# A new order of all engines' stages in a two-layer graph attention kernel

### What does this kernel compute?

```python
def _gat(inp, adj_mask, W, a):
    h = jnp.matmul(inp, W)
    F_ = h.shape[-1]
    f1 = jnp.matmul(h, a[:F_, 0])
    f2 = jnp.matmul(h, a[F_:, 0])
    e = jax.nn.leaky_relu(f1[:, :, None] + f2[:, None, :], ALPHA)
    if adj_mask is not None:
        e = jnp.where(adj_mask[None, :, :] > 0, e, NEG_INF)
    att = jax.nn.softmax(e, axis=2)
    h_prime = jnp.einsum('bij,bjf->bif', att, h)
    return jax.nn.elu(h_prime)
...
out = jax.nn.relu(jnp.matmul(x, mlp1_w) + mlp1_b)      # 256 -> 512
residual = out
out = _gat(jax.nn.relu(out), None, W_fc, a_fc)         # no mask
out = jax.nn.elu(out) + residual
out = jax.nn.relu(jnp.matmul(out, mlp2_w) + mlp2_b)    # 512 -> 256
residual = out
out = _gat(jax.nn.relu(out), adj, W_hand, a_hand)      # masked
out = jax.nn.elu(out) + residual
return layernorm(x + jax.nn.relu(out))
```

### What was edited?

Weights and biases are loaded from ScalarE's queue, and SyncE's queue begins with x. The second layer's weights and the masks, which were loaded and prepared behind the first body, are loaded inside it (`late_loads`) and prepared on VectorE behind batch 0's ranks (`late_weights`). The order of the stages in every engine's body is new, and some stages move across the border between two bodies. ScalarE also does one exponential of a single column ahead of its first body. The diff, cut (in SyncE's, TensorE's, VectorE's and ScalarE's bodies only parts are shown):

```diff
@@ SyncE
+            def late_loads(b):
+                if b != 0:
+                    return
+                sp.dma_start(flat(ahs), ah.partition_broadcast(P)).then_inc(S["ld_ah"], 16)
+                w.wait_ge(S["wa_done"], 2 * KH)
+                sp.dma_start(w2s, w2.rearrange("(k p) n -> p k n", p=P)).then_inc(S["ld_w2"], 16)
...
+                for t in range(NT):
+                    sp.dma_start(adjs[t], adj[t * P:(t + 1) * P, :]).then_inc(S["ld_adj"], 16)
             def body(i):
-                store_carry(i + 2)
                 store_out(i, 2)
...
+                load_x(i + 4, 3)
+                late_loads(i + 4)
                 store_v(i + 3, 1)
...
                 load_totals(i + 3)
+                store_carry(i + 3)
@@ TensorE
             def body(i):
-                mlp1(i + 3, 2, 0)
-                mlp1(i + 3, 2, 1)
-                p_transpose(i + 1, 0, 0)
-                proj1(i + 3, 2, 0)
-                p_transpose(i + 1, 0, 1)
                 proj1(i + 3, 2, 1)
                 p_transpose(i + 1, 1, 0)
                 proj1(i + 3, 3, 0)
                 p_transpose(i + 1, 1, 1)
                 agg(i + 1, 0)
...
                 proj1(i + 4, 1, 1)
+                mlp1(i + 4, 2, 0)
+                mlp1(i + 4, 2, 1)
                 carry(i + 3)
+                p_transpose(i + 2, 0, 0)
+                proj1(i + 4, 2, 0)
+                p_transpose(i + 2, 0, 1)
@@ VectorE
+            def late_weights(b):
+                if b != 0:
+                    return
+                w.wait_ge(S["ld_w2"], 16)
+                split(w2h[:, :, :], w2l[:, :, :], w2s, 5)
...
+                for t in range(NT):
+                    w.wait_ge(S["ld_adj"], 16 * NT)
+                    dve.tensor_scalar(noD[:, t, :], adjs[t], 0, None, ALU.is_le).then_inc(S["noD_done"], 1)
+                w.wait_ge(S["noD_done"], NT)
             def body(i):
-                logits(i + 1, 0)
-                logits(i + 1, 1)
...
+                elu2(i + 1, 0)
+                norm_in(i + 1, 0)
                 gather_sum(i + 2, 0)
-                logits(i + 1, 3)
+                p_copy(i + 1, 2)
                 gather_sum(i + 2, 1)
                 elu1(i + 2, 0)
                 gather_sum(i + 2, 2)
...
                 places(i + 3)
+                late_weights(i + 3)
...
+                logits(i + 2, 0)
+                logits(i + 2, 1)
+                o1_evac(i + 4, 2)
                 norm_out(i + 1, 2)
@@ ScalarE
             def body(i):
-                carry_evac(i + 2)
-                h1_evac_b(i + 3, 1)
-                attend(i + 1, 0)
...
                 g2_copy(i + 2)
+                h1_evac_b(i + 4, 1)
+                o1_evac(i + 4, 2)
+                attend(i + 2, 0)
+                carry_evac(i + 3)
+                p_copy(i + 2, 0)
+                attend(i + 2, 1)
+                o1_high(i + 4, 2)
+
+            act.dma_start(w1f[:, :, :], w1.rearrange("(k p) n -> p k n", p=P)).then_inc(S["ld_w0"], 16)
+            act.dma_start(wfs, wf.rearrange("(k p) n -> p k n", p=P)).then_inc(S["ld_w1"], 16)
...
+            act.activation(sg[:, 0:1], one1[:, :], ACT.Exp)
@@ GpSimd
             def body(i):
-                gather(i + 2, 1)
-                gather(i + 2, 2)
+                rstd(i, 3)
                 gather_carry(i + 2, 0)
                 gather_carry(i + 2, 1)
-                gather(i + 2, 3)
                 gather_carry(i + 2, 2)
                 gather_carry(i + 2, 3)
                 gather(i + 2, 4)
+                gather(i + 2, 5)
+                gather(i + 2, 6)
                 gather_carry(i + 2, 4)
-                gather(i + 2, 5)
+                gather(i + 2, 7)
                 gather_carry(i + 2, 5)
-                gather(i + 2, 6)
                 gather_carry(i + 2, 6)
-                gather(i + 2, 7)
+                rstd(i + 1, 0)
                 gather_carry(i + 2, 7)
                 all_max(i + 3)
-                rstd(i + 1, 0)
+                rstd(i + 1, 1)
                 scatter(i + 3, 0)
...
-                rstd(i + 1, 1)
                 rstd(i + 1, 2)
-                rstd(i + 1, 3)
                 gather(i + 3, 0)
+                gather(i + 3, 1)
+                gather(i + 3, 2)
+                gather(i + 3, 3)
```

More of the change, by code:

```diff
@@ L289, in body @@
                 store_v(i + 3, 6)
+                store_v(i + 3, 7)
                 store_u(i + 3, 6)
-                store_v(i + 3, 7)
                 store_u(i + 3, 7)
                 load_totals(i + 3)
[L295 to L299, removed]
+                store_carry(i + 3)
             for i in range(-4, B):
                 body(i)
[L302 to L311, removed]
             for c in range(2):
@@ L511, in body @@
                 agg(i + 1, 0)
+                mlp1(i + 3, 3, 0)
+                proj1(i + 3, 3, 1)
                 p_transpose(i + 1, 2, 0)
-                proj1(i + 3, 3, 1)
-                mlp1(i + 3, 3, 0)
+                proj1(i + 3, 4, 0)
                 p_transpose(i + 1, 2, 1)
+                agg(i + 1, 1)
+                g_transpose(i + 2, 0)
+                p_transpose(i + 1, 3, 0)
                 mlp1(i + 3, 3, 1)
-                g_transpose(i + 2, 0)
-                agg(i + 1, 1)
                 g_transpose(i + 2, 1)
-                proj1(i + 3, 4, 0)
+                proj1(i + 3, 5, 0)
+                proj1(i + 3, 4, 1)
+                p_transpose(i + 1, 3, 1)
+                agg(i + 1, 2)
                 g_transpose(i + 2, 2)
[L522 to L525, removed]
+                proj1(i + 3, 5, 1)
+                p_transpose(i + 1, 4, 0)
                 g_transpose(i + 2, 3)
-                agg(i + 1, 2)
-                p_transpose(i + 1, 4, 0)
-                proj1(i + 3, 5, 1)
                 proj1(i + 3, 6, 0)
+                p_transpose(i + 1, 4, 1)
+                proj1(i + 3, 6, 1)
+                proj1(i + 3, 7, 0)
                 mlp2(i + 2, 0)
+                agg(i + 1, 3)
+                p_transpose(i + 1, 5, 0)
                 g_transpose(i + 2, 4)
-                proj1(i + 3, 6, 1)
-                p_transpose(i + 1, 4, 1)
+                proj1(i + 3, 7, 1)
                 g_transpose(i + 2, 5)
-                proj1(i + 3, 7, 0)
-                agg(i + 1, 3)
+                mlp2(i + 2, 1)
+                p_transpose(i + 1, 5, 1)
+                agg(i + 1, 4)
                 g_transpose(i + 2, 6)
-                proj1(i + 3, 7, 1)
                 g_transpose(i + 2, 7)
-                mlp2(i + 2, 1)
                 f2_spread(i + 3)
                 mlp2(i + 2, 2)
-                agg(i + 1, 4)
+                agg(i + 1, 5)
                 below(i + 3, 0)
-                p_transpose(i + 1, 5, 0)
                 below(i + 3, 1)
@@ L564, in body @@
                 p_transpose(i + 1, 7, 1)
-                mlp2(i + 2, 3)
+                mlp1(i + 4, 1, 0)
+                proj2(i + 2, 0)
                 agg(i + 1, 7)
+                mlp1(i + 4, 1, 1)
                 proj1(i + 4, 0, 0)
-                proj1(i + 4, 0, 1)
+                proj2(i + 2, 1)
+                proj2(i + 2, 2)
                 sums_v(i + 3, 0)
                 sums_u(i + 3, 0)
-                proj2(i + 2, 0)
+                proj2(i + 2, 3)
                 sums_v(i + 3, 1)
                 sums_u(i + 3, 1)
-                proj2(i + 2, 1)
+                proj2(i + 2, 4)
                 sums_v(i + 3, 2)
                 sums_u(i + 3, 2)
-                proj2(i + 2, 2)
+                proj2(i + 2, 5)
                 sums_v(i + 3, 3)
                 sums_u(i + 3, 3)
-                proj2(i + 2, 3)
+                proj2(i + 2, 6)
                 sums_v(i + 3, 4)
                 sums_u(i + 3, 4)
-                proj2(i + 2, 4)
+                proj1(i + 4, 0, 1)
                 sums_v(i + 3, 5)
-                proj2(i + 2, 5)
                 sums_u(i + 3, 5)
+                proj2(i + 2, 7)
                 sums_v(i + 3, 6)
-                proj2(i + 2, 6)
                 sums_u(i + 3, 6)
-                proj2(i + 2, 7)
                 sums_v(i + 3, 7)
@@ L823, in norm_out, with split, attention_columns @@
                         .then_inc(S["o_done"], 1)
+            def split(hi, lo, src, parts):
+                dve.tensor_copy(hi, src).then_inc(S["wh_done"], 1)
+                w.wait_ge(S["wh_done"], parts)
+                dve.tensor_tensor(lo, src, f(hi), ALU.subtract).then_inc(S["wl_done"], 1)
+            def attention_columns(src, row, K, junk, done):
+                for k in range(K):
+                    for a in range(2):
+                        w.wait_ge(S["wa_done"], done)
+                        dve.tensor_tensor_reduce(junk, src[:, k, :], row[:, a, :], 1.0, 0.0, ALU.mult,
+                                                 ALU.add, wa[:, k, a:a + 1]).then_inc(S["wa_done"], 1)
+                        done += 1
+                w.wait_ge(S["wa_done"], done)
+            def late_weights(b):
```

(127 more changed lines are left out.)

117 lines of the change are left out of this document (41 added, 76 removed).

### What does the profiler show before the change?

How to read it: one execution, slowest core, us unless ns; L and a number is a source line. 1 busy time by engine, 2 the same in 40 slices (tenths; PEclk the granted TensorE clock), 3 DMA queues, 4 the chain that set the end, 5 groups by cost and what they waited for, 6 DMA issues and landing times.

```text
span 2352.6 us, 36943 instructions
## 1 busy us (share of the span) xinstructions
PE 1944.4 (83%) x11968; PEld 1717.9 (73%) x11968; DVE 1574.5 (67%) x3498; ACT 1449.3 (62%) x2689; POOL 585.9 (25%) x573
## 2 busy tenths in 40 slices
PE   4676989798988989898898979989897988877675
PEld 4665878777877878787787778778787877776554
DVE  4434767675866767586677758677775867776655
ACT  1545766575766657576666657666665766765543
POOL 0132222223222222323222222322223232222200
PEclk8777989998989989899999999999998999988788
DMA  4363637356363745636273564637266463726510
GB/s 148 122 164 117 183 85 219 87 200 144 131 169 79 222 90 203 141 131 179 86 218 78 205 140 149 163 88 227 64 206 139 158 160 99 203 69 202 117 36 28
DMA packets 142836, 332.29 MB, mean 141 GB/s; under 512 B 16147, under 2 KB 33299, under 8 KB 142645
## 3 DMA queue, kind: packets, MB, share of 16 engines
q0 software_dynamic: 47104, 169.11, 28.8%
q1 hardware_dynamic: 95540, 160.82, 20.3%
HBM read 210.51 MB, written 119.35 MB: 140 GB/s over the span
## 4 chain that ended last, share of the span: by engine, by line
DMA 39%; PE 19%; DVE 13%; issue 12%; ACT 9%; POOL 6%; SPq 1%; POOLq 1%; ACTq 0%; DVEq 0%
DMA got<-sums,idx 21%; POOL got L1324 6%; DMA got<-carries,idx 5%; PE pair L497 5%; DMA carries<-share 4%; DMA sums<-share 4%; PE pair L338 2%; PE pair L460 2%; ACT signs L1049 2%; DVE xm L771 2%; PE pair L417 2%; DVE xb L609 1%; DMA vb<-in_x 1%; PE pair L384 1%; PE pair L320 1%
## 5 line engine op out<-in xcount | busy, mean ns | idle before, releaser
L497 PE MATMUL pair<-h,pt 128*128 128x256 f32 x2048 | 484.0, 390 | 0.0
L497 PEld LDWEIGHTS pair<-h,pt 128*128 128x128 f32 x2048 | 393.6, 198 | 54.0
L1324 POOL DMA_INDIRECT got<-carries,idx x128 | 218.1, 1704 | 604.7 <-DMA got<-sums,idx 329.9
L320 PE MATMUL pair<-wfh,o1h 128*128 128x258 f32 x1024 | 325.1, 317 | 40.2 <-issue 23.9
L720 DVE SCALAR_TENSOR_TENSOR got<-got,bc 128x516 f32<-128x516 f32 x128 | 96.8, 756 | 366.8 <-DMA got<-carries,idx 366.6
L1095 ACT ACTIVATE share<-got,one,rz 128x512 f32<-128x512 f32 x128 | 104.1, 814 | 362.5 <-DVE rz L723 362.5
L322 PE MATMUL pair<-wfh,o1l 128*128 128x258 f32 x1024 | 307.0, 300 | 0.0
L321 PE MATMUL pair<-wfl,o1h 128*128 128x258 f32 x1024 | 306.7, 300 | 0.0
L338 PE MATMUL pair<-xf,w1f 128*128 128x256 f32 x1024 | 290.0, 438 | 18.7 <-DMA xf<-in_xT 12.4
L338 PEld LDWEIGHTS pair<-xf,w1f 128*128 128x128 f32 x1024 | 217.6, 221 | 61.8 <-issue 28.6
L320 PEld LDWEIGHTS pair<-wfh,o1h 128*128 128x128 f32 x1024 | 211.2, 206 | 45.1 <-issue 44.2
(11 more groups left out here) (134 smaller groups left out, 4482.1 us busy)
## 6 DMA issues: line engine op xcount, KB each, us to landing
sums<-share SPq DMA_DIRECT2D x256, 258.0 KB, 2.3
rows<-sorted_rows SPq DMA_DIRECT2D x128, 258.0 KB, 4.5
xf<-in_xT SPq DMA_DIRECT2D x64, 256.0 KB, 4.9
vb<-in_x SPq DMA_DIRECT2D x64, 256.0 KB, 3.8
out<-vb SPq DMA_DIRECT2D x64, 256.0 KB, 3.3
sorted_rows<-rows,idx POOLq DMA_INDIRECT x128, 3.8
got<-sums,idx POOLq DMA_INDIRECT x128, 5.7
got<-carries,idx POOLq DMA_INDIRECT x128, 6.4
```

Source lines behind the costliest of these rows:

```text
L320: nc.tensor.matmul(dst, ah_, bh_, start=start, stop=False)
L497: mm = nc.tensor.matmul(bank[7][:, 0:O], pt[:, s, (c % 4) * P:(c % 4 + 1) * P], h2[:, c, 0:O], start=c == 0, stop=c == NT - 1)
L1324: pool.indirect_dma_start(got[:, n % SG, :], None, tab_c, bass.IndirectOffsetOnAxis(ap=idx3[:, 2, t:t + 1], axis=0), compute_op=ALU.add)\
```

### How fast was the old version?

| | |
|---|---|
| median of 3 runs | 2346.69 us (2346.48 to 2352.01) |
| the profiled execution | 2354.34 us, span 2352.6 us, granted TensorE clock 0.905 |
| TensorE matmul busy | 1944.4 us, 83% |
| VectorE busy | 1574.5 us, 67% |
| ScalarE busy | 1449.3 us, 62% |
| GpSimd busy | 585.9 us, 25% |
| chain that ended last | DMA 39%, PE 19%, DVE 13%, issue 12%, ACT 9%, POOL 6% |

### What was predicted before the run?

The prediction took TensorE's 117.6 us of work per period as the limit unless the clock rises. Periods, start and tail summed as 2346.7 - 120 - 12 - 10 = 2205 us, range 2110 to 2320 us.

### Faster or slower?

New time over old: 0.8837, so faster.

The changed kernel takes 2078.88 us (median of 4 runs, 2070.53 to 2082.3), the kernel before 2349.35 us beside it: a ratio of 0.8837, 95% interval 0.8797 to 0.8877.

What follows compares the result with a forecast made beforehand.

Steps and rivals of the forecast that it cites:

- the gather phase: From first carry gather to last tile's sum, 53 us, where TensorE's waiting sits; the new gather order should take some 15 us.
- a gain of half the idle time, 8 us a period: In each period TensorE waits about 17 us; half counted as recovered, 8 us, 15 times 8 = 120 us.
- the start: Before batch 0's ranks, the 12.3 us adjacency load and 4.3 us mask pass leave the way; counted as 12 us.
- TensorE's 117.6 us as the limit of a period: TensorE's busy time in a 135.0 us period; no arithmetic goes away, so it stays the limit unless the clock rises.
- gathers 0 to 3 ahead of the carries: Gathers of sums issued before the carry gathers; with 4 to 6 together, some 15 us off the 53 us.
- stages "put ahead of the gather phase": The attention's first transposes, logits and exponentials and more first MLP moved earlier, giving TensorE work in that phase; no separate size.
- The tail: After the last period, the shorter gather chain was to give perhaps 10 us.
- The rival: VectorE's first gathered sum behind an aggregation's result, stages waiting crosswise: period 137 us, kernel 2365 us; chance of slower 0.14.

### Why the time fell further than predicted

**The main cause.** GpSimd issued, for tiles 4 to 7, each gather of sums only when the carry gather of the tile before had been issued, and that one stood 4 to 6 us, mostly for a landing: four rounds of 6 to 9 us. With gathers 4, 5 and 6 issued together and 7 ahead of the carry gather of tile 5, and nothing else changed in the kernel before, it took 2160.16 us, 0.9189 of it; with the whole new gather order alone 2161.05 us. Put back in the changed kernel, the old gather order cost 168 us of the 270. The chain from a batch's first carry gather to its last became 34 us in place of 49. In the kernel with the gather order alone, TensorE's wait for the ELU of the gathered tiles fell from 112.2 to 4.1 us; its idle time fell by 116 us in all, and it was busy 78 us less for the same matmuls, at a clock of 0.937 in place of 0.905.

**Right: where the time lay.** The prediction put the gain on the gather phase, about 15 us off a chain of 53 us from the first carry gather to the last tile's sum (its rows began at the second carry gather, two microseconds behind), and on TensorE's idle time there. Counted so, the chain fell by 11.6 us, from 55.8 to 44.2 us on the mean of the batches; only to the last carry gather's issue was it 15 us. The carry gathers landed later, 9.1 us behind their issue in place of 6.4, which is about the difference.

**Wrong: a gain of half the idle time, 8 us a period.** The prediction took the 17 us of a period in which TensorE stood idle and counted half of them as gained; no measurement stood behind the half. The period fell by 17.3 us, and 15 periods gave 259 us, not 120: 12.3 us of a period are idle time, which fell from 17.4 to 5.1 us, and 4.8 us are the clock (next paragraph).

More than half of the idle time went because two parts of the change act on it. The gather order shortens the wait for the ELU of the gathered tiles, by 108 us in all in the kernel before and by 122 us in the changed one. The other engines' orders shorten the waits for the attention's exponentials and copies (85.4 to 24.1 us) and for the totals of the sorted blocks (31.1 to 6.0 us), and some smaller ones. The waits are not independent: with the old gather order in the changed kernel the wait for the ELU grew from 112.2 to 206.5 us (with the new one 84.9 us are left of it), and the kernel still took only 2246.69 us, 110 us under the kernel before, of which the start alone gave 17. The separate gains, 195 us for the gather order and 110 us for the rest, add up to 305 us, 35 more than the whole.

**Wrong: TensorE's 117.6 us as the limit of a period.** The prediction held that figure fixed "unless the clock rises", and reckoned nothing for it. The clock rose from 0.90 to 0.97 in a period, and the same matmuls took 4.8 us less; over the whole execution TensorE was busy 93 us less, a third of the 284 us by which the span fell. Idle time and clock belong together. The carry matmuls wait for the totals; when a quarter of the first MLP was put back behind them in the changed kernel, TensorE stood 3.8 us, and then its 16 matmuls of that quarter took 6.21 us in place of 3.61. Its granted clock was 1.00 up to the end of that wait, 0.67 in the carry matmuls, 0.50 (1.2 GHz) in the first half of the 6.21 us, and 1.00 (2.4 GHz) again behind them. That one exchange of two stages cost 50 us. The Trainium skill, in "TensorE: Matmul & The Clock Gate", section "HAM oscillation — how this bites in real kernels", says that matmuls behind a wait for DMA start at the lower clock; this trace agrees, with the 0.67 and 0.50, and those 6.21 and 3.61 us.

**Wrong in detail: gathers 0 to 3 ahead of the carries.** They were counted as part of the 15 us. Gathers 0 to 2 stood ahead of them before as well, and gather 3 moved alone gave 24 us, 2327.03 us: gather 4 had to wait for tile 0's buffer all the same, and came 14.4 us behind the first carry gather in place of 15.9.

**Misread: stages "put ahead of the gather phase".** In the diff, transposes, logits and exponentials leave one body's beginning for the end of the body before. As an engine runs its bodies one behind the other, crossing that border alone changes nothing in its order: on TensorE the first transposes stand behind the carry matmuls as before. Of the stages at that border, what moved ahead of the carry matmuls there was the first MLP's third quarter, and that was worth the 50 us above. On ScalarE the first exponential did come ahead of the evacuation of the carries, and on VectorE the first logits ahead of two output stages; what these gave was not measured by itself.

**The head and the tail.** The start was put at 12 us; alone it brought batch 0's first carry gather 16.6 us sooner, and the kernel to 2339.23 us, while the whole change kept 9.6 us in the head. In the changed kernel's chain, signs, an evacuation and the places of the gathers (VectorE's `starts`) lie there between the masks and the sums; which of them costs the 7 us between the two was not separated. The tail was put at 10 us and gave 15.

**The rival didn't come.** The prediction's way to a slower kernel was that the first gathered sum, which stands behind an aggregation's result on VectorE now, would wait for it. It began 7.6 us behind the first carry gather, 7.9 us before (means of the batches), and the period is 118.3 us and not 137.

The wait of a carry gather for its own tile's landing stayed in every kernel; the Trainium skill, in "DMA: Bandwidth & Descriptors", section "Rules for kernel authors", says that an accumulating DMA beside another access of the same bytes must wait for the earlier DMA's semaphore. No run here shows what happens without it.

What stays open is which moves shortened the wait on the attention: the orders of TensorE, VectorE, ScalarE and SyncE's transfers hang together, and apart from that quarter of the first MLP they were not taken apart.

### What carries over to other kernels?

Where an in-order queue issues a transfer and right behind it something that waits for its landing, each pair costs a landing, here 6 to 9 us with the issues. As many independent transfers as there are free buffers belong ahead of the first dependent one: for tiles 4 to 7 that alone gave 191 us here, while the gather of tile 3, which had stood in the shadow of another wait, gave 24. The first place to look is the idle time that the profile shows behind each issue. Count TensorE's idle time together with the clock that follows it, since a wait can also slow the matmuls behind it, as one of 3.8 us did here. And add up all of the engine's waits, since one that is shortened can come back at the next place in its queue. Read the orders of looped bodies as a ring: a stage moved across the border of two bodies has moved only if its neighbours changed.

### What did the runs show of the hardware?

A carry gather, which adds to what lies in SBUF, landed later where the gathers ahead of it were issued together: the median time to landing went from 6.4 to 9.1 us, that of the plain gathers only from 5.7 to 6.0 (before, then after):

```profile
got<-sums,idx POOLq DMA_INDIRECT x128, 5.7
got<-carries,idx POOLq DMA_INDIRECT x128, 6.4
```

```profile
got<-sums,idx POOLq DMA_INDIRECT x128, 6.0
got<-carries,idx POOLq DMA_INDIRECT x128, 9.1
```

It goes with the gather order, whatever the other engines do: in the four kernels that issue gathers 4 to 6 together the carry gathers' median is 7.9 to 9.1 us, in the four that don't 6.3 to 6.7 us. What makes them later, the number in flight or the load on the DMA engines, no run here takes apart. The longer landing takes back part of what overlapping gains: from first to last issue the chain of a batch is 15 us shorter, to the last tile's sum 11.6 us.

TensorE's granted clock was 1.00 up to the end of an idle stretch of 3.8 us, 0.67 and then 0.50 in the matmuls behind it, and 1.00 again later. This is one stretch of one kernel and gives no rule, but in that kernel the two groups of matmuls behind such a stretch were slower by 12.7 and 19.1 us over the 16 batches.
